# The last pass of a mixture-of-experts kernel: root before the scatter, shift and product later, last sum on GpSimd

### What is the reference?

```python
h = layernorm(x + o, g1, b1)
...
topv, topi = jax.lax.top_k(probs, K)                    # K = 2 of E = 8 experts
...
h1 = jax.nn.gelu(jnp.einsum('bsd,edf->ebsf', h, w1) + bb1[:, None, None, :])
y = jnp.einsum('ebsf,efd->ebsd', h1, w2) + bb2[:, None, None, :]
moe = jnp.einsum('ebsd,bse->bsd', y, w)
return layernorm(h + moe, g2, b2)                       # and: x = x + this
```

### What was edited?

`root` of a round now stands ahead of that round's scatter. `shifts` comes one round later than before and `norm` and `gain` two rounds later. `last` moves from VectorE to GpSimd, behind the scatter of a round one later than its round was. A group whose forerunner's `sums` lies past the last slot now comes at least 8 rounds after it: group 15 moves from round 76 to 80.

```diff
-            soonest = max(soonest, at[-1] + (3 if at[-1] < SLOTS else 1))
+            soonest = max(soonest, at[-1] + (3 if at[-1] < SLOTS else 8))
...
-NORM_AT = [c + 3 for c in SUM_AT]
-GAIN_AT = [c + 5 for c in SUM_AT]
+SHIFT_AT = [c + 4 for c in SUM_AT]
+NORM_AT = [c + 5 for c in SUM_AT]
+GAIN_AT = [c + 7 for c in SUM_AT]
...
-LAST_AT = [c + 6 for c in SUM_AT]
+LAST_AT = [c + 7 for c in SUM_AT]
...
# GpSimd
+            def last(g):
+                n = g % NB_G
+                pool.wait_ge(s_gain, g + 1)
+                pool.wait_ge(s_xb, g + 1)
+                nc.gpsimd.tensor_tensor(G[:, n, 1], G[:, n, 0], kept["x1"][:, 4 * g:4 * g + 4, :], ALU.add).then_inc(s_last, 1)
+
             for s in range(END):
+                for g in range(GROUPS):
+                    if ROOT_AT[g] == s:
+                        root(g)
                 if s < SLOTS:
                     scatter(s)
                 for g in range(GROUPS):
-                    if ROOT_AT[g] == s:
-                        root(g)
+                    if LAST_AT[g] == s:
+                        last(g)
...
# VectorE
-            def last(g):
-                n = g % NB_G
-                dve.wait_ge(s_gain, g + 1)
-                dve.wait_ge(s_xb, g + 1)
-                nc.vector.tensor_tensor(G[:, n, 1], G[:, n, 0], kept["x1"][:, 4 * g:4 * g + 4, :], ALU.add).then_inc(s_last, 1)
...
-                    if NORM_AT[g] == s:
+                    if SHIFT_AT[g] == s:
                         shifts(g)
                     if GAIN_AT[g] == s:
                         gain(g)
-                    if LAST_AT[g] == s:
-                        last(g)
```

### What does the profiler show before the change?

One profiled execution on the slowest core, in us unless ns is written; L12 is line 12 of the kernel. 1 busy time (PEld: TensorE's weight loads), 2 busy tenths in 40 slices (PEclk: granted clock), 3 DMA queues, 4 the chain that ended last, 5 costly groups with the idle time before them and its releaser, 6 DMA issues. The chain is left out here.

```text
span 1079.3 us, 25610 instructions
## 1 busy us (share of the span) xinstructions
PE 900.2 (83%) x7463; PEld 739.8 (69%) x7463; DVE 806.6 (75%) x2271; ACT 720.2 (67%) x1759; POOL 599.0 (55%) x813
## 2 busy tenths in 40 slices
PE   2569999999999999989999898339997886868861
PEld 1457777777767767767777565229997886868861
DVE  2559889899999999999998786736664664656654
ACT  4667888889888878878866556317765554555542
POOL 8002354547766667777686657735664454445443
PEclk9559999999999999999999998659997887888776
DMA  1044435434544545454354550532342333424322
GB/s 54 30 126 107 130 94 141 102 107 111 143 117 119 130 106 142 106 142 118 109 135 121 128 141 22 142 96 82 95 137 79 104 114 96 121 81 126 105 63 58
DMA packets 137335, 115.51 MB, mean 107 GB/s; under 512 B 17632, under 2 KB 125796, under 8 KB 137200
## 3 DMA queue, kind: packets, MB, share of 16 engines
q1 hardware_dynamic: 127984, 96.42, 34.5%
q0 software_dynamic: 8640, 16.93, 4.9%
q10 hardware_dynamic: 576, 0.53, 0.2%
HBM read 61.12 MB, written 52.58 MB: 105 GB/s over the span
## 5 line engine op out<-in xcount | busy, mean ns | idle before, releaser
L603 POOL TENSOR_SCALAR_AFFINE_SELECT b_PT<-b_PT 128x256 f32<-128x256 f32 (+1 forms) x384 | 194.2, 521 | 182.5 <-ACT b_PT L800 179.2
L1123 DVE TENSOR_REDUCE b_m_neg<-b_ps_m 128x2 f32<-128x512 f32 (+1 forms) x384 | 256.2, 680 | 40.6 <-PE b_ps_m L1550 22.0
L800 ACT ACTIVATE b_PT<-b_ps_s 128x512 f32<-128x512 f32 x384 | 224.0, 598 | 56.8 <-PE b_ps_s L1526 27.5
L1955 POOL DMA_INDIRECT results<-e_Y,e_X x142 | 156.1, 1099 | 169.7 <-DVE e_Y L2043 144.1
L2146 PE MATMUL e_ps_y<-c_w,e_h 128*128 x1136 | 162.5, 304 | 54.6 <-ACT e_h L2004 54.6
L2146 PEld LDWEIGHTS e_ps_y<-c_w,e_h 128*128 128x128 f32 x1136 | 153.9, 218 | 57.6 <-issue 57.6
L2004 ACT ACTIVATE e_h<-e_ps,e_bb 128x256 f32<-128x256 f32 x284 | 113.2, 471 | 72.9 <-PE e_ps L2138 72.5
L643 POOL DMA_INDIRECT slots<-c_pay,b_pos x128 | 131.0, 1024 | 42.8 <-issue 30.9
L1550 PE MATMUL b_ps_m<-c_QK 128*128 128x256 f32 x512 | 120.7, 324 | 0.0
L1529 PE MATMUL b_ps_s<-c_QK 128*128 128x512 f32 x256 | 117.8, 470 | 1.0 <-ACT b_PT L800 0.9
L1543 PE MATMUL b_ps_m<-c_QK 128*128 128x128 f32 x512 | 97.2, 314 | 0.0
(11 more groups left out here) (230 smaller groups left out, 2131.0 us busy)
## 6 DMA issues: line engine op xcount, KB each, us to landing
c_QK<-qk_scr SPq DMA_DIRECT2D x128, 192.0 KB
qk_scr<-b_qk_hi SPq DMA_DIRECT2D x64, 256.0 KB, 2.7
e_X<-slots SPq DMA_DIRECT2D x71, 130.0 KB, 2.2
qk_scr<-b_qk_lo SPq DMA_DIRECT2D x32, 256.0 KB, 3.0
f_G<-results SPq DMA_DIRECT2D x32, 256.0 KB, 3.3
a_X<-in_L_attn_x_dram SPq DMA_DIRECT2D x16, 256.0 KB, 6.4
x<-a_X SPq DMA_DIRECT2D x16, 256.0 KB, 3.3
b_X<-x SPq DMA_DIRECT2D x32, 128.0 KB, 5.9
```

The lines of the kernel that those rows point to most:

```text
L603: nc.gpsimd.affine_select(out=tri, in_=tri, compare_op=ALU.is_ge, fill=0.0, base=0, pattern=[[0, tri.shape[1]], [1, P]], channel_multiplie ...
L800: nc.scalar.activation(PT[:, g % 2, q % 3], ps_s[:, q % 2], ACT.Exp, scale=HD ** -0.5).then_inc(s_e, 1)
L1123: nc.vector.tensor_reduce(out, scores, AX.X, ALU.max, negate=True).then_inc(s_red, 1)
L1955: nc.gpsimd.indirect_dma_start(dram["results"][:, :], bass.IndirectOffsetOnAxis(X[:, j % NB_X, u, D:D + 1].bitcast(u32), 0), Y[:, n, u, :] ...
```

### How fast was the old version?

| | before |
|---|---|
| time, median of 3 runs | 1079.33 us |
| the profiled execution's own time | 1081.07 us |
| its span in the profile | 1079.3 us |
| PE busy | 900.2 us (83%) |
| DVE (VectorE) busy | 806.6 us (75%) |
| ACT (ScalarE) busy | 720.2 us (67%) |
| POOL (GpSimd) busy | 599.0 us (55%) |
| granted clock of PE, 760 to 800 us | 1.00 |
| granted clock of PE, 840 to 960 us | 0.83 |

### What was predicted before the run?

The prediction took VectorE's wait for GpSimd's root to set the pace, with TensorE's 3.45 us a slot without it. It summed 1079 - 86 + 9 = 1002 us, range 988 to 1026.

### Did it help?

Change in run time: -5.6%.

The changed kernel takes 1018.67 us, the median of four runs (1014.37 to 1022.83), against 1079.11 us of the kernel before (1077.46 to 1080.09) on the same chips: a ratio of 0.9441, 95% interval 0.9397 to 0.9485, or 60.4 us less. The forecast was 1002 us, 77 less. The profiled execution took 1017.04 us, its span is 1014.9 us.

What follows compares the result with a forecast made beforehand.

Steps and rivals of the forecast that it cites:

- The main cause of the gain: In the round of `shifts`, VectorE stands still 3.86 us until GpSimd's root ends; the change takes that wait away.
- That margin: Root follows `means` directly on GpSimd, and `shifts` comes about a slot and a half after the root's end.
- the price of the sum on GpSimd: GpSimd takes over a 128x512 sum, priced at 1.28 us from an equal one, against 0.68 on VectorE.
- GpSimd's three slots with a group: About six scatters of 1.3 us, a root of 1.4 and the sum on GpSimd: some 10.4 us.
- TensorE's 10.35: Three slots without the wait, at TensorE's pace of 3.45 us each, against 16.92 us with one wait.
- some 9 us for slips: Allowance of some 9 us for rounds in which GpSimd or VectorE falls behind.
- a tail that was called about even: Behind the slots, root comes sooner but the last two groups stand strictly one after the other: about even.
- The 86: About 13 groups between slots, each saving 6.6 us of wait and lower-clock second product: 86 us at most.
- The way to a slower time: GpSimd falls behind in dense rounds, scatters and roots come late, VectorE waits again; slower given 0.04.
- Its 1088 us: Time of the slower case: waits as before, plus 16 sums of 1.28 us and some 4 us of tail.

### Why the forecast had the direction and missed a fifth of the gain

**The main cause of the gain was named rightly: VectorE no longer stands still for GpSimd's root.** Before, each of 16 shifts waited for it, 60.8 us in all; in the changed kernel 9.1 us are left, 8.8 of them behind the last slot. The 71 slots shrank from 330.7 to 260.9 us, more than the wait itself: TensorE's own waits in them went from 54.6 to 13.0 us, and its granted clock over the slots with groups from 0.83 to 0.98. Runs confirm the cause from two sides. With only the last sum moved to GpSimd and everything else as before, the kernel took 1081.44 us, no difference. With all of the change but that move, it took 1001.23 us, 78 less.

**Which part of the change frees VectorE.** The forecast gave it to the root's new place together with the later shift, and had the root follow the means directly and end a slot and a half, 5.2 us, ahead of the shift. That margin didn't come about. Between the means and the root GpSimd still makes scatters of the slot before: in the first 14 groups the root ended 6.0 us after the means (median; 7.0 before), and the shift started 0.9 us after the root's end (median). The wait went even so, because the shift comes a round later. The later steps (shift, norm and gain) are enough: with the root put back behind the scatter the kernel took 1015.58 us. With the steps put back early and the root left in front it took 1031.10 us, as the shifts waited 38.1 us; but that too is about 50 us less than the 1081.44 us with neither (all three have the sum on GpSimd; in the last it stands a round sooner and the last groups stand closer). So each part alone brings most of the gain, and the two don't add up.

**The step that failed: the price of the sum on GpSimd.** The forecast priced it rightly by itself (1.28 us, measured 1.29) and set GpSimd's three slots with a group at 10.4 us (its terms add up to 10.5), level with TensorE's 10.35, with some 9 us for slips. In place of that, three slots cost GpSimd 6 x (1.155 + 0.30) + 1.29 + 1.07 + 0.47 = 11.6 us: six scatters with their pauses, the sum, the root's power and its addition. The scatters were put at 1.3 us each with the pause, and took 1.455; in the kernel before they had taken 1.40:

```profile
L1955 POOL DMA_INDIRECT results<-e_Y,e_X x142 | 156.1, 1099 | 169.7 <-DVE e_Y L2043 144.1 <-issue 25.6
```

The root's addition went from 0.26 to 0.47 us. The slots came to 17.6 us over TensorE's pace, where the forecast had 9. With the sum back on VectorE the same working gives 6 x (1.179 + 0.30) + 1.09 + 0.45 = 10.4 us for GpSimd, the slots came to 9.6 us over TensorE's pace, the tail to 24.0 us, and the kernel took 1001.23 us instead of 1018.67. (The medians carry this; of the slots alone, two executions with nothing changed in them differed by 5.7 us.) So the sum is what failed the forecast, and its 1002 us was met by another kernel than the one it was made for: nearly term by term, but not by foresight. By which way the sum costs is less clear. Loads of results ended 22.1 us of waits of VectorE, where there were none before, but 16.0 us are left without the sum, so most of these waits aren't its price. And GpSimd, though over its limit by the working above, still waited for VectorE for 13.0 of the 154 us of the slots with groups: that it couldn't hold the pace is argued from means, not shown.

**The second miss: a tail that was called about even.** It went from 23.0 to 32.4 us. The chain of waits of the changed kernel shows why (start us, length us, what):

```profile
984.63 1.40 POOL results L1956
...
986.33 0.97 POOL results L1956
...
987.61 0.97 POOL results L1956
988.58 1.30 POOL f_G L1971
989.90 0.38 SPq L1931
...
990.45 0.38 SPq L1926
990.87 3.49 DMA f_G<-results
994.38 1.26 DVE f_G L2059
...
998.74 1.26 POOL f_G L1971
1000.01 0.38 SPq L1931
1000.56 0.38 SPq L1926
1000.98 3.45 DMA f_G<-results
```

TensorE's last matmul of the second product starts at 982.5 us, and GpSimd still has scatters and a sum of an earlier group to make. SP's queue holds that group's store (L1931) ahead of a later group's load (L1926), so the load starts only at 990.45 behind the sum's end, and the last load only at 1000.56, behind the next sum but one. The last sum, moved to GpSimd, gates loads that have nothing to do with it. With the sum on VectorE the last load started 10.2 us behind that matmul instead of 18.1, and the tail was 24.0 us. Closing up the last two groups alone gave 1014.46 us, and its interval overlaps that of the changed kernel.

**The account.** The forecast had 86 us off less 9 for slips, 77. The 86 was sized well: the slots before stood 87 us over TensorE's pace (330.7 us, against 243.3 for 71 slots at 3.45 us from the first matmul of the second product to the last). The profiled execution has 69.8 off in the slots, 9.4 more in the tail, and 4.0 off ahead of the slots, where nothing was changed: 64.4 in this execution, 60.4 in the medians. The way to a slower time that the forecast named, GpSimd falling behind, came about in part: it cost the 17.4 us of the sum, and not the whole gain. Its 1088 us doesn't follow from the terms given for it: 1079 + 16 x 1.28 + 4 is 1103 us, or 1093 with the 10.9 us of sums that leave VectorE.

**What stays open.** Whether these 17.4 us come from late scatters, from stores and loads behind the sum (shown for the tail alone), or from VectorE's stretched instructions can't be told apart in full. With a fill of 1.30 us on GpSimd in the sum's place, the store behind it, and the sum on VectorE, the kernel took 1019.51 us, so the sum's own reading of tiles isn't needed for the cost. But that fill stretched VectorE's casts too.

### What carries over to other kernels?

Where one engine waits in the middle of its program for another's result, move the consumer a round later first: here that took over 60 us by itself. Moving the producer earlier took about 50 by itself, and added nothing to the other; so test the two apart before paying for both. Before work is moved to an engine that looks idle, look at its load at the pace that the rest of the change will bring, not at the old one: the same sum cost nothing on GpSimd while the slots were slow (busy 108.6 of 221 us without it), and 17.4 us once they were fast (123.5 of 154 with it). And look at what stands in a DMA queue behind the moved work's result: in the tail here, stores that waited for the sum held up the loads behind them.

### What was unexpected of the hardware?

In these traces VectorE and GpSimd hold each other up over whole instructions. In this stretch of the changed kernel's timeline a cast that usually takes 0.69 us takes 2.45: it starts while a scatter is issued, and ends at 825.61 us, 0.56 us after GpSimd's sum. TensorE waits 2.85 us for what follows on VectorE.

```profile
822.64 1.11 POOL L1956 DMA_INDIRECT results<-e_Y,e_X  x1 [0.30 <-issue]
...
823.16 2.45 DVE L2033 CAST e_w<-c_w1s 128x1024 fp32r x1
...
823.75 1.30 POOL L1971 TENSOR_TENSOR f_G<-f_G,c_x 128x512 f32<-128x512 f32 x1
...
826.14 0.39 PE L2138 MATMUL e_ps<-e_x_hi,e_w 128*128 128x256 f32 x1 [2.85 <-DVE e_x_lo L2038]
```

It goes the other way too: the scatters take 0.97 us at best, 13 of 142 took over 1.5 us (4 before), and all 13 overlap one of VectorE's casts, as 68 of all 142 do. These long scatters don't come from the sum: with it on VectorE there were 17. In the changed kernel VectorE's casts, copies and two-input operations stretched; with the fill, which reads nothing, mainly the casts did (785 ns, while the sum of 128x256 stayed at 414). Which instructions it hits depends on the order: with the sum on GpSimd but the steps early, the casts stayed at 693 ns.

The Trainium skill, page "SBUF — State Buffer", section "Who interferes with whom", says that VectorE and GpSimd share a pair of ports, held for a whole instruction: a copy or cast of VectorE in a two-port mode contends with any GpSimd instruction, an operation with two SBUF inputs only with one that reads SBUF. These traces agree: both kinds stretched beside the sum (455 and 766 ns in place of 417 and 705), of these two the cast alone beside the fill (785 and 414 ns). Which mode the casts run in, no run here shows.
